# Taking the next image's statistics in the convolution, and normalising its chunks in the two inverses

## What was changed

The 14 measurements of the next image are put into the convolution, one after each bank; what follows from them (mean and variance of the groups) is computed in the mixing of u0. The seven chunks are normalised and split in every second step of the two inverses (four in u0's, three in u1's), and SyncE stacks each of them and loads a later one after every second store.

```diff
+        SPLIT = NE // 2
-                for q in range(NCH + 1):                      # SyncE, measure_loads
+                for q in range(NCH + 2):
...
-            def split_loads(n, nn):
...
+            def store_and_split(n, u, p, after, nn):
+                for e in range(NE):
+                    sp.wait_ge(S["o_ready"], u * NE + e + 1)
+                    sp.dma_start(outv[...], O[:, e % 2, :, :]).then_inc(o_out[e % 2], 16)
+                    q = p * SPLIT + e // 2
+                    if e % 2 and q < NCH:
+                        stack_chunk(nn, q)
+                        if q + 2 < NCH:
+                            load_chunk(after, NCH + q + 2)
...
-                store(b, b * UNITS, 0)
-                split_loads(nxt, b + 1)
-                store(b, b * UNITS + 1, 1)
+                for p in range(UNITS):
+                    store_and_split(b, b * UNITS + p, p, nxt, b + 1)
...
-                mixing(u0, 0, lambda: shift_sums(b), scale_row, lambda: None)       # TensorE
-                inverse(u0, 0, lambda: group_moments(b + 1),
+                def next_moments():
+                    pe.wait_ge(S["g_chain"], (b + 1) * G_LINKS)
+                    group_moments(b + 1)
+                mixing(u0, 0, lambda: shift_sums(b), scale_row, next_moments)
+                inverse(u0, 0, lambda: None,
...
                         rp_hi(u, 0)                            # ScalarE, mixing
-                        if p == 1:
-                            ring_hi(nn, 0, 0, xc[:, 1, :], None)
...
-                    if p == 1 and o % 2 == 1:
-                        e = o // 2
-                        ring_hi(nn, t * 2 + 1 + e, 1 - e, xc[:, e, :], t + e)
...
                             t_hi(u + 1, s, NEXT_BANKS[s % 2])  # ScalarE, inverse
+                    q = p * SPLIT + e // 2
+                    if e % 2 == 0 and q < NCH:
+                        ring_hi(nn, q, q % 2, xc[:, (q + 1) % 2, :], q // 2 if q >= 2 else None)
...
-                if p == 0:                                     # VectorE, mixing
-                    measure(nn, 0, 0, 0, 1)
-                    measure(nn, 1, 0, 1, 1)
-                else:
-                    normalise(nn, 1, 4)
...
-                    e = o // 2                                 # VectorE, a mixing's step
-                    if p == 0:
-                        measure(nn, g, 1 - e, o % 2, t + 1 + e)
-                    elif o % 2 == 0:
-                        normalise(nn, e, t + 5)
...
-                if p == 1:                                     # VectorE, inverse
-                    small(-1)
+                small(-1)
                 i_lo(u, 0)
-                if p == 0:
-                    small(-1)
                 for e in range(NE - 1):
+                    q = p * SPLIT + e // 2
+                    if e % 2 == 0 and q < NCH:
+                        normalise(nn, (q + 1) % 2, 4 + (q + 1) // 2)
...
-                pairs(dve, 0, NCONV - 2, lambda kk, o, t: conv(b, kk, o))
+                def bank(kk, o, t):
+                    conv(b, kk, o % 2)
+                    measure(nn, kk, o // 2, o % 2, t + 1)
+                pairs(dve, 0, NCONV - 2, bank, unroll=4)
                 conv(b, NCONV - 2, 0)
+                measure(nn, NCONV - 2, 0, 0, NCH // 2 + 1)
                 conv(b, NCONV - 1, 1, True)
+                measure(nn, NCONV - 1, 0, 1, NCH // 2 + 1)
...
                     gn1_columns(glink)                         # VectorE, columns()
-                mixing(u0, 0, nn, (columns, rows), lambda: None)
-                moments(nn, link)
+                    moments(nn, link)
+                mixing(u0, 0, (columns, rows), lambda: variance(nn, link))
                 def small0(e):
                     if e == -1:
-                        variance(nn, link)
-                    if e == 5:
                         pooled(nn, link)
...
+            def ring_chunk(nn, q):                             # GpSimd
+                ring_lo(nn, q, q % 2, xc[:, (q + 1) % 2, :])
-            def next_low(u):
+            def next_low(u, nn):
                 for n in range(NTL):
+                    ring_chunk(nn, n)
                     pool.wait_ge(S["i1_done"], u * NE + (n + 1) * (TLC // EG))
                     low_copy(u + 1, n)
...
-                        if p == 1:                             # GpSimd, mixing
-                            ring_lo(nn, 0, 0, xc[:, 1, :])
-                    if p == 1 and o % 2 == 1:
-                        e = o // 2
-                        ring_lo(nn, t * 2 + 1 + e, 1 - e, xc[:, e, :])
...
+                mixing(b * UNITS, 0, lambda: power("pow0", ...))
+                next_low(b * UNITS, b + 1)
+                mixing(b * UNITS + 1, 1, lambda: None)
+                for q in range(SPLIT, NCH):
+                    ring_chunk(b + 1, q)
```

More of the change, by code:

```diff
@@ L262, in stack_chunk @@
                                      xring[64 * f:64 * f + 64, q % 2, part, :, :]).then_inc(xs_in[q % 2], 16)
-            def split_loads(n, nn):
[L265 to L274, removed]
-                    sp.wait_ge(S["o_ready"], u * NE + e + 1)
-                    sp.dma_start(outv[bass.ds(n, 1), :, bass.ds(e * EG + p * PC, EG), :].rearrange("a h c w -> (a h) c w"),
-                                 O[:, o % 2, :, :]).then_inc(o_out[o % 2], 16)
-                pairs(sp, 0, NE, one)
+            def store_and_split(n, u, p, after, nn):
+                for e in range(NE):
+                    sp.wait_ge(S["o_ready"], u * NE + e + 1)
+                    sp.dma_start(outv[bass.ds(n, 1), :, e * EG + p * PC:(e + 1) * EG + p * PC, :].rearrange("a h c w -> (a h) c w"),
+                                 O[:, e % 2, :, :]).then_inc(o_out[e % 2], 16)
+                    q = p * SPLIT + e // 2
[3 more added lines that the diff above has]
+                            load_chunk(after, NCH + q + 2)
             for s in range(2):
@@ L698, in ring_hi, with mixing @@
                     .then_inc(S["chunk_hi"], 1)
-            def mixing(u, p, nn, biased):
+            def mixing(u, p, biased):
                 z_hi(u, p, 0, 0, False)
@@ L727, in mixing, with inverse @@
                     t_hi(u + 1, 0, NEXT_BANKS[0])
-            def inverse(u, p, small):
+            def inverse(u, p, nn, small):
                 i_hi(u, 0)
@@ L765, in _ @@
                 act.wait_ge(S["g_chain"], b * G_LINKS + G_SCALES)
[L766 to L769, removed]
+                mixing(u0, 0, lambda: act.wait_ge(S["g_chain"], b * G_LINKS + G_BIAS))
+                inverse(u0, 0, b + 1, lambda: None)
+                mixing(u1, 1, None)
+                inverse(u1, 1, b + 1, lambda: expo(b + 1))
         @block.vector
@@ L974, in output, with mixing @@
                                        ALU.mult, ALU.add).then_inc(S["o_ready"], 1)
-            def mixing(u, p, nn, scales, between):
+            def mixing(u, p, scales, between):
                 if p == 0:
@@ L1105, in columns @@
                     gn1_columns(glink)
-                mixing(u0, 0, nn, (columns, rows), lambda: None)
-                moments(nn, link)
+                    moments(nn, link)
+                mixing(u0, 0, (columns, rows), lambda: variance(nn, link))
                 def small0(e):
                     if e == -1:
-                        variance(nn, link)
-                    if e == 5:
                         pooled(nn, link)
-                inverse(u0, 0, small0)
-                mixing(u1, 1, nn, (lambda: None, lambda: None), lambda: hidden(nn, link))
+                inverse(u0, 0, nn, small0)
+                mixing(u1, 1, (lambda: None, lambda: None), lambda: hidden(nn, link))
                 steps = [None]
@@ L1125, in small1 @@
                             next(steps[0], None)
-                inverse(u1, 1, small1)
+                inverse(u1, 1, nn, small1)
                 for _ in steps[0]:
@@ L1173, in low_copy, with mixing @@
                 ins.then_inc(S["tl_done"], 1)
-            def next_low(u):
+            def ring_chunk(nn, q):
+                ring_lo(nn, q, q % 2, xc[:, (q + 1) % 2, :])
+            def next_low(u, nn):
                 for n in range(NTL):
+                    ring_chunk(nn, n)
                     pool.wait_ge(S["i1_done"], u * NE + (n + 1) * (TLC // EG))
                     low_copy(u + 1, n)
-            def mixing(u, p, nn):
+            def mixing(u, p, after):
                 r_lo(u, 0, 0)
@@ L1198, in mixing @@
                         low_copy(u, o)
+                after()
                 pairs(pool, 2, NG, step, unroll=4, skip=1)
@@ L1222, in _ @@
                       k["half"][:].to_broadcast([128, UNITS]))
[L1223 to L1228, removed]
+                mixing(b * UNITS, 0, lambda: power("pow0", "a_chain", (b + 1) * A_LINKS + A_VARIANCE, RS, VAR, k["half"][:]))
+                next_low(b * UNITS, b + 1)
+                mixing(b * UNITS + 1, 1, lambda: None)
+                for q in range(SPLIT, NCH):
```

(1 more changed line is left out.)

## The computation

```python
# x: (16, 64, 112, 112) float32
def _gn(v, G=32, eps=1e-5):                      # 2 channels to a group
    g = v.reshape(B_, G, C_ // G, H_, W_)
    m = jnp.mean(g, axis=(2, 3, 4), keepdims=True); s = jnp.var(g, axis=(2, 3, 4), keepdims=True)
    return ((g - m) / jnp.sqrt(s + eps)).reshape(v.shape)

def _L0_conv_ref(x, conv_w, att_w1, att_w2):     # x is the normalised image
    pooled = jnp.mean(x, axis=(2, 3))
    aw = jax.nn.softmax(jax.nn.relu(pooled @ att_w1.T) @ att_w2.T, axis=1)
    out = conv3x3(x, conv_w)                     # K = 4 kernels, weighted by aw
    return jnp.einsum('bkohw,bk->bohw', out, aw)

def _svt(x, w1, w2, b1, b2):                     # _L1_conv_ref
    yl, yh = _dtcwt_fwd(x)                       # filters along W and H
    # yh: two complex mixings of channels in blocks of 16, relu after the first
    return _dtcwt_inv(yl, yh2)

x = x + _L0_conv_ref(_gn(x), ...)
x = x + _L1_conv_ref(_gn(x), ...)
```

## The kernel as it stood

| What | Value |
|---|---|
| time, median of 3 runs | 4312.8 us |
| the profiled execution's own time | 4309.7 us |
| its span in the profile | 4307.9 us |
| busy TensorE / VectorE / ScalarE / GpSimd | 92% / 59% / 48% / 36% |
| mean granted TensorE clock | 0.986 of full |
| chain of waits that ended last | issue 40%, TensorE 29%, GpSimd 26%, VectorE 2% |

### Profiler output for the unedited kernel

How to read it: one execution, slowest core, us unless ns; L and a number is a source line. 1 busy time by engine, 2 the same in 40 slices (tenths; PEclk the granted TensorE clock), 3 DMA queues, 4 the chain that set the end, 5 groups by cost and what they waited for, 6 DMA issues and landing times.

```text
span 4307.9 us, 162188 instructions
## 1 busy us (share of the span) xinstructions
PE 3952.7 (92%) x63236; PEld 3370.0 (78%) x63236; DVE 2526.0 (59%) x4308; ACT 2067.2 (48%) x3740; POOL 1538.9 (36%) x1193
## 2 busy tenths in 40 slices
PE   6989999899999999999999999999999999999998
PEld 5778787777877778787787877878778787777877
DVE  3765727657375563756637466374664746647376
ACT  2544625445254552545536455363553635536355
POOL 3333413334143441433414334242343423334233
PEclk9999999999999999999999999999999999999999
DMA  3130211302113020120302213022130221302113
GB/s 93 39 85 22 73 30 39 85 25 73 26 46 77 26 74 24 51 73 26 76 25 57 64 29 78 22 62 57 31 78 24 65 50 33 80 25 68 43 34 80
DMA packets 197166, 222.82 MB, mean 52 GB/s; under 512 B 135184, under 2 KB 166816, under 8 KB 196512
## 3 DMA queue, kind: packets, MB, share of 16 engines
q1 hardware_dynamic: 196640, 215.51, 19.6%
HBM read 108.49 MB, written 51.38 MB: 37 GB/s over the span
## 4 chain that ended last, share of the span: by engine, by line
issue 40%; PE 29%; POOL 26%; DVE 2%; POOLq 1%; ACT 1%; SPq 0%; DMA 0%; DVEq 0%
POOL R L1152 10%; PE PS L456 7%; POOL Y L1144 6%; PE PS L479 5%; POOL xring L1156 4%; PE PS L346 4%; POOL RP L1162 3%; PE PS L442 3%; POOL TL L1171 3%; PE PS L469 3%; PE PS L451 2%; PE PS L465 2%; PE PS L360 1%; PE PS L364 1%; ACT rt L666 1%
## 5 line engine op out<-in xcount | busy, mean ns | idle before, releaser
L346 PEld LDWEIGHTS PS<-w,xs 128*128 (+1 forms) x13500 | 953.4, 99 | 133.7 <-issue 94.4
L346 PE MATMUL PS<-w,xs 128*128 128x192 f16 (+2 forms) x13500 | 981.0, 233 | 65.6 <-issue 56.0
L1152 POOL TENSOR_TENSOR R<-rt,R 128x672 f16<-128x672 f32 x416 | 614.3, 1477 | 686.8 <-DVE R L941 686.8
L777 DVE TENSOR_TENSOR x<-PS,x 112x512 f32 (+1 forms) x224 | 154.9, 692 | 835.2 <-ACT Y L647 780.0
L641 ACT CAST x<-PS 112x512 f32 (+1 forms) x224 | 131.1, 585 | 879.0 <-PE PS L346 879.0
L666 ACT ACTIVATE rt<-PS,b1s 128x448 f32<-128x448 f32 (+1 forms) x896 | 435.8, 539 | 220.9 <-POOL R L1152 170.2
L777 DVE TENSOR_TENSOR Y<-PS,Y 128x256 f32 (+3 forms) x896 | 456.1, 550 | 130.3 <-ACT Y L674 127.6
L399 PE MATMUL PS<-Z,m1w 64*128 64x336 f16 x5376 | 476.2, 308 | 22.7 <-ACT rt L666 17.8
L1144 POOL TENSOR_TENSOR Y<-Y 112x512 f32<-112x512 f32 x208 | 263.7, 1268 | 645.4 <-ACT Y L647 645.4
L777 DVE TENSOR_TENSOR I<-PS,I 112x896 f16<-112x896 f32 x256 | 279.3, 1091 | 335.8 <-ACT I L688 335.8
L688 ACT CAST I<-PS 112x896 f16<-112x896 f32 x256 | 231.7, 905 | 485.8 <-PE PS L456 485.8
(11 more groups left out here) (125 smaller groups left out, 7112.4 us busy)
## 6 DMA issues: line engine op xcount, KB each, us to landing
xc<-in_x SPq DMA_DIRECT2D x448, 224.0 KB, 3.5
xs<-xring SPq DMA_DIRECT2D x476, 114.0 KB, 2.3
out<-O SPq DMA_DIRECT2D x256, 196.0 KB, 2.4
Y<-in_x SPq DMA_DIRECT2D x14, 224.0 KB, 5.3
k_cw<-in_cw SPq DMA_DIRECT2D x1, 1152.0 KB, 5.0
xc<-in_m1raw SPq DMA_DIRECT2D x1, 256.0 KB, 2.7
rt<-in_m2raw SPq DMA_DIRECT2D x1, 128.0 KB, 2.6
k_m1s<-in_m1s SPq DMA_DIRECT2D x1, 128.0 KB, 2.8
```

The lines of the kernel that those rows point to most:

```text
L346: i = mm(PS[:, 6 + slot, lo * C:(hi + 1) * C], xsw[:, bass.ds((kk * ROWS + row) * WP + dx, LW)], w16[:, part, w0:w0 + (hi - lo + 1) * C], ...
L777: return v.tensor_tensor(o, a, b_, op)
L1152: v.tensor_tensor(bands(slot, 1), rt[:, :, :, :], bands(slot, 0), ALU.subtract).then_inc(S["r_lo"], 1)
```

## Timing with the edit

The edit saved 2.8% of the run time.

The changed kernel takes 4186.6 us (median of 4 runs, 4183.8 to 4190.8) against 4308.6 us for the kernel before (4 runs): the ratio is 0.972, 95% interval 0.9699 to 0.9741. It is 122 us faster; 94 us were forecast.

A forecast was written before the change was run, and what follows sets the result against it. Mixings were taken as paced by GpSimd's R subtractions, inverses and convolution by TensorE alone. Terms 4.2 + 0.4 + 2.3 - 0.6 - 0.4 = 5.9 us per image, 94 us in all, gave 4218 us, 8 in 10 between 4165 and 4285.

The forecast's parts named there:

- that term: u1's mixing: without chunk work eleven steps fall from 3.88 to 3.5 us each, saving 4.2 us per image.
- Its mechanism: Mixings: GpSimd's R subtractions set the pace; in u1's, its ring work stretches VectorE's cast of R, one to 1.72 us.
- The first mixing: u0's mixing: 2.3 us per image saved over four and seven steps, less 0.6 us for moments and variance.
- The seven later steps: u0's mixing, after the four steps with TL copies: from 3.55 to 3.48 us each.
- The charge for moments and variance: u0's mixing: 0.6 us lost, with moments ahead of the first cast of R and variance after the fourth step.
- 0.4 us per image was charged: Inverses: normalisation and high half go into VectorE and ScalarE gaps of 0.88 and 1.97 us; 0.4 us per image charged.
- the feared way to a slower kernel: Inverses: seven chunks each delay TensorE 0.95 us, mixings gain half, time near 4370 us; chance of slower 0.07.
- 0.4 forecast: End of u1's mixing, where the last chunk meets the last groups: 0.4 us per image saved.
- The sum: Whole kernel: 4.2 + 0.4 + 2.3 - 0.6 - 0.4 = 5.9 us per image, 94 us over 16 images.

## Review

### Why the prediction was right in direction and range, and which terms were not

**The main cause, as forecast: the chunk work came out of a mixing that it slowed.** The seven chunks were normalised and split in the mixing of u1, where groups pass from engine to engine and every engine works in program order. Without them that mixing takes 40.58 us per image for 46.65, 97 us over 16 images, of 122 us in all. TensorE's wait for Z, VectorE's low part behind the first filter, fell from 75.7 to 14.5 us in the span; with the measurements alone moved it was 51.3.

**The size of that term was too small.** The forecast took eleven steps of that mixing, from one group's R subtraction on GpSimd to the next, as 3.88 us each with the chunks and 3.5 without: 4.2 us per image. Measured, these eleven steps lost 5.64 us, and the step ahead of them, which the forecast left out, 0.43. Of the missing 1.4 us, 1.1 is the 3.40 us that a step takes without the chunks. The other 0.4 is the image that was read: its clock stayed full in u1's mixing, but in 6 of 15 images TensorE's granted clock was at its lower level (1.2 GHz) for 3.41 us there, and these mixings take 47.42 us for 46.13. In the changed kernel's trace the clock never falls there. The forecast didn't look at the clock, which makes 0.52 of the 6.07 us.

**It also didn't name a wait that left with the work.** VectorE waited 24.7 us in the span, once per image, for a chunk still being loaded, and the groups behind it waited as well. With the load issued ahead of four other DMAs, and nothing else changed, the kernel before took 4282.2 us for 4305.9: the wait, with the fall of the clock that followed it in 6 images of 15, was worth 24 us.

**Its mechanism was partly wrong.** The prediction named GpSimd's work, which stretches VectorE's cast of R (one took 1.72 us, without it 0.51), and before the experiments GpSimd's part was held to be the largest. Cut to almost nothing, GpSimd's part gave back 0.99 us of the mixing per image, VectorE's normalisation 1.91, ScalarE's copy 0.01; GpSimd's and VectorE's together 3.94. Without the clock's 0.52 us these are 0.47, 1.39, 0.02 and 3.43, and the whole move 5.56. The effects don't add: what one part gives back alone is less than what it gives back beside another. How the last 2.1 us divide stays open; up to 0.8 us of them is the load wait that remained with two parts cut, and the one-element operations with their waits remained too.

**The first mixing: 1.7 us per image forecast, 1.31 measured, and not from where it was expected.** The four steps in which GpSimd also copies TL were to fall from 4.26 to 3.8 us once the measurements were gone. They take 4.24: GpSimd has no idle moment there, and with the measurements alone moved the four together fell only from 16.93 to 16.69 us. Spreading the copies brought them to 3.56 us and the changed kernel to 4155.2 us. The seven later steps gained 1.1 us, twice the 0.5 forecast, and the first one 0.26.

**The charge for moments and variance was a gain.** 0.6 us per image was set against their new place in the first mixing. They cost 0.29 us there (43.88 us, 43.59 with the measurements alone moved), all of it in the fourth of the steps that copy TL, where GpSimd now also computes the variance's power (0.82 us in one image). The inverse of u0, at whose head they stood, is 0.94 us shorter, all of it between its first and second step (3.48 to 2.54 us; the other steps are the same to 0.01 us). There the kernel before let TensorE wait 0.3 us per image for the moments, a wait that is gone. With the measurements alone moved these 0.94 us are not gained, and with the chunk work in the inverses cut to nearly nothing they still are. The moments and the variance were not moved back alone.

**The inverses carry the chunks for nothing.** 0.4 us per image was charged; with the chunk work there cut to almost nothing the changed kernel took 4184.3 us for 4186.6. The gap of 0.88 us on VectorE held the 0.74 us normalisation with 0.23 us left, so the feared way to a slower kernel, each chunk delaying TensorE by 0.95 us, did not come about.

**The convolution takes the measurements nearly for nothing; the top of the loop is open.** The convolution grew by 0.21 us. The end of u1's mixing and its inverse fell by 0.69 us, 0.4 forecast; 0.18 of it is the clock. The top of the loop over images takes 0.96 us more per image between the two traces, which no term foresaw. That size isn't established: with two parts of the chunk work cut in u1's mixing and the loop's top as it was, the kernel before took 11.69 us there, for 10.83 in its own trace and 11.79 in the changed kernel's, and single images vary from 9.2 to 14.0 us. Moving the first two loads away left 11.79 us.

**The sum came nearer than its terms.** Per image, u1's mixing with its end was 2.2 us better than forecast and the inverse of u0 1.3 us better, the first mixing 0.4 us and the rest 1.3 us worse. That these partly cancel, to 7.7 us for 5.9, is luck.

### What to carry to other kernels

Side work belongs in a stage where one engine is full and the others have gaps in each step, not in one where several engines pass the same data on in order: look for the gap in brackets and compare it with the operation. Price a move by the waits that leave with it, a double-buffered load for instance, as well as by busy time, and look at several images and at the granted clock in each before you divide a gain among parts. And before you credit a step to the engine that you relieve, look which engine in that step has no bracket at all.

### What the runs showed of the hardware

Some of VectorE's operations from SBUF to SBUF lengthen beside GpSimd's; those of the mixings that read PSUM don't, and neither do the measurements (0.62 us with and without GpSimd at work). In the changed kernel, VectorE in order of time, beside GpSimd's TL copies of 1427.35 and 1430.86 and its R subtraction of 1429.46:

```profile
1427.51 1.17 DVE L939 CAST R<-rt 128x672 f16<-128x672 f32 x1
1428.60 1.01 DVE L775 TENSOR_TENSOR Y<-PS,Y 128x512 f16<-128x512 f32 x2
1429.54 1.87 DVE L775 TENSOR_TENSOR lt<-k_lowf,gst 112x448 f32<-112x448 f32 x1
```

The cast takes 1.17 us for 0.51, the product 1.87 us for the 0.62 that it takes alone; each of the two subtractions from PSUM (1.01 us in all) keeps its time. The Trainium skill, in "Advanced Engine Details and Errata", section "VectorE Performance Modes", says that VectorE's second SBUF port is shared with GpSimd, so that GpSimd's instructions and VectorE's two-port ones block each other. The trace agrees for the cast, with the numbers above; the sentence speaks of two-port instructions alone, and no run here shows whether the product is one.

TensorE's granted clock is at its lower level (1.2 GHz) for 3.41 us in 6 of 15 of u1's mixings of the kernel before. In each, TensorE had just waited 1.4 to 1.7 us for VectorE; a mixing with such a stretch takes 47.42 us on average, the nine others 46.13, though VectorE waits for a chunk in them too.

TensorE stands idle at the top of the loop over images in every trace, 54.9 to 72.8 us in the span before convolution matmuls. The Trainium skill, in "Runtime: NRT & Kernel Launch", section "Instruction fetch mechanics", says that a taken branch to code not held near the engine waits for a DMA that fetches it. The place agrees; no run here shows that this is the cause, and with the first two loads of an image moved to an earlier stage it was 67.0 us, still in that range.
